# Turning the fetched rows of a mixture of experts: by way of DRAM and VectorE in place of TensorE

### What is the reference?

```python
scores = x @ Wr.T + br
w = softmax(scores); idx = top_k(scores + biases_N, 2); val = w[idx] / sum(w[idx])
for each expert n:                     # 8 experts, D = 512, H = 1024
    h = x @ Wl1[n] + bl1[n]            # 512 -> 2048
    y[n] = (silu(h[:, :H]) * h[:, H:]) @ Wl2[n] + bl2[n]
x = x + sum over the two chosen experts of val * y[n]
```

### What does the change do?

The fetched rows of steps 2 and later are stored to DRAM by one DMA, loaded back by four DMAs, one for each group of 32 partitions, so that block (a, c) of the rows lies where block (c, a) was, and turned in blocks of 32 x 32 by a VectorE transpose into one buffer, `x_turned_sb` (the tile `zeros`). ScalarE issues these DMAs, in quarters 2 and 3. VectorE's transpose stands behind quarter 0, and the split (`rows_hi`, `rows_lo`) behind quarter 1. `load_b1` moves from quarter 1 to quarter 3. The feature that ends up on a partition is numbered otherwise, so the rows of `Wl1` are reordered on the host and the turns that stay on TensorE read every fourth feature. Step 1's rows are still turned by TensorE.

```diff

     whole = rows // DMA * DMA
     return [(0, whole), (whole, rows)] if whole < rows else [(0, rows)]
+
+
+def features(rows, k):
+
+    return rows.rearrange("p (n k) -> p k n", k=KT)[:, k, :]


 def as_f32(ap):
...
                     pe.wait_ge(row_loaded[0], DMA)
                     bank = s_next("rows")
                     for kk in range(KT):
-                        last = pe.transpose(bank[:, P * kk:P * kk + P], rows[:, 0, P * kk:P * kk + P], ident[:, :])
+                        last = pe.transpose(bank[:, P * kk:P * kk + P], features(rows[:, 0, :], kk), ident[:, :])
                     last.then_inc(s_ready, 1)

                 def up(q, k0, k1):
...
                     choose(B - 1, B, part)


-def moe_phase(nc, sems, *, routing, places, experts, signals, h, w1, w2, b1, b2, ident, out):
+def moe_phase(nc, sems, *, x_fetched, routing, places, experts, signals, h, w1, w2, b1, b2, ident, out):

...
         g_sb = c.sb("e_g_sb", [P, 2, HC])
         g_hi = c.sb("e_g_hi", [P, 2, HT, P], F32R)
         g_lo = c.sb("e_g_lo", [P, 2, HT, P], F32R)
-        t_bank = [c.bank(f"e_t_bank{i}") for i in range(2)]
+        t_bank = c.bank("e_t_bank")
+        x_turned_sb = zeros
         g_bank = [c.bank(f"e_g_bank{i}") for i in range(2)]
         y_bank = [c.bank(f"e_y_bank{i}") for i in range(2)]
         u_bank = experts["banks"]
...
         w2hi_ready, w2_ready, xhi_ready, up_ready, b1_loaded = (signals[n] for n in ("w2hi_ready", "w2_ready", "xhi_ready", "up_ready", "b1_loaded"))
         c.sems += w1_loaded + w2_loaded + x_loaded + b1_loaded + [w1hi_ready, w1_ready, x_row_ready, w2hi_ready, w2_ready, xhi_ready, up_ready]
         t_ready = c.sem("e_t_ready")
+        x_stored, x_moved, x_turned = c.sem("e_x_stored"), c.sem("e_x_moved"), c.sem("e_x_turned")
         t_free = c.sem("e_t_free")
         b2_loaded = [c.sem(f"e_b2_loaded{i}") for i in range(2)]
         u_free = c.sem("e_u_free")
...

             @block.tensor
             def _(pe):
-                def turn(st, slot, uses):
-
-                    pe.wait_ge(x_loaded[slot], uses * DMA)
-                    pe.wait_ge(t_free, st + 1)
+                def turn_second():
+
+                    pe.wait_ge(x_loaded[1], DMA)
                     for k in range(KT):
-                        last = pe.transpose(t_bank[slot][:, P * k:P * k + P], x_in[:, slot, P * k:P * k + P], ident[:, :])
+                        last = pe.transpose(t_bank[:, P * k:P * k + P], features(x_in[:, 1, :], k), ident[:, :])
                     last.then_inc(t_ready, 1)

                 def up(st, q, slot):
...
                     last.then_inc(down_done, 1)

                 def step(st, i, k):
-                    turn(st + 1, (k + 1) % 2, use(i, k, 1))
                     for q in range(HCH):
                         n = (q + 2) // HCH
                         up(*ahead(st, q, 2), (k + n) % 2)
...

                 def last_step(st, i, k):

-                    pe.wait_ge(t_ready, st + 2)
-                    pe.sem_inc(t_ready, 1)
                     for q in range(HCH):
                         if q + 2 < HCH:
                             up(st, q + 2, k % 2)
...
                             pe.sem_inc(gT_ready, 1)
                         down(st, q, k % 2)

-                pe.sem_inc(t_ready, 2)
                 pe.sem_inc(up_ready, HCH)
                 pe.sem_inc(down_done, HCH)
                 pe.sem_inc(gT_ready, 2)
...
                 pe.matmul(rank, places["ones"][:, 0:QR], te(before[:, FIRST_TILES:TILES, :]), start=False, stop=True)
                 pe.matmul(total, places["ones"][:, :], before[:, TILES, :], start=True, stop=True).then_inc(rank_ready, 1)
                 turn_gated(0, 0)
+                turn_second()
                 step(0, 0, 0)
                 pe.wait_ge(table_ready, 1)
                 last = pe.value_load(step_table[0:1, LAST_AT:LAST_AT + 1], min_val=0, max_val=LOOPS - 1)
...

             @block.scalar
             def _(act):
-                def turn(st, slot):
-                    act.wait_ge(t_ready, st + 2)
-                    act.activation(xT_hi[:, slot, :, :], t_bank[slot][:, :].rearrange("p (k n) -> p k n", k=KT), ACT.Copy).then_inc(xhi_ready, 1)
+                def rows_hi(st, slot):
+                    if isinstance(st, int):
+                        act.wait_ge(t_ready, 1)
+                        turned = t_bank[:, :]
+                    else:
+                        act.wait_ge(x_turned, st - 1)
+                        act.wait_ge(up_ready, st * HCH)
+                        turned = x_turned_sb[:, :]
+                    act.activation(xT_hi[:, slot, :, :], turned.rearrange("p (k n) -> p k n", k=KT), ACT.Copy).then_inc(xhi_ready, 1)
+
+                def store_rows(slot, uses):
+
+                    act.wait_ge(x_loaded[slot], uses * DMA)
+                    act.dma_start(x_fetched[slot], x_in[:, slot, :]).then_inc(x_stored, DMA)
+
+                def move_rows(st, slot):
+
+                    act.wait_ge(x_stored, (st - 1) * DMA)
+                    for c in range(KT):
+                        act.dma_start(x_in[DH * c:DH * c + DH, slot, :].rearrange("i (a n) -> i a n", a=KT),
+                                      x_fetched[slot, :, P * c:P * c + P].rearrange("(a i) n -> i a n", a=KT)).then_inc(x_moved, DMA)

                 def silu(st, q):
                     act.wait_ge(g_done, st * HCH + q + 1)
...
                                 same_weights(st, q)
                         else:
                             same_weights(st, q)
-                        if q == 0:
-                            turn(st + 1, 1 - j)
                         if q == 1:
+                            rows_hi(st + 1, 1 - j)
+                        if q == 2:
+                            store_rows(j, use(i, k, 2))
+                        if q == HCH - 1:
+                            move_rows(st + 2, j)
                             load_b1(act, later, j)
                         if q == 2:
                             act.wait_ge(b2_loaded[j], use(i, k, 0) * DMA)
...
                 act.wait_ge(table_ready, 1)
                 run(act, step)
                 pairs = pairs_of(act)
+                act.wait_ge(x_moved, (pairs * 2 + 1) * (KT * DMA))
                 for j in range(2):
                     act.wait_ge(b1_loaded[j], (pairs + 2 - j) * DMA)
                     act.sem_inc(slot_turn, 1)
...
                     pool.tensor_copy(y_weight[:, j:j + 1], table_sb[:, bass.ds(spot, 1), 1]).then_inc(y_row_ready, 1)

                 def step(st, i, k):
-                    pool.wait_ge(t_ready, st + 2)
+                    pool.wait_ge(t_free, st + 3)
                     pool.sem_inc(fetch_turn, 1)
                     fetch(st + 2, k % 2)
                     rows_and_weights(st, i, k)
...
                     pool.sem_inc(fetch_turn, 1)
                     pool.indirect_dma_start(out, bass.IndirectOffsetOnAxis(ap=y_row[:, j:j + 1], axis=0), zeros[:, :], None,
                                             compute_op=ALU.add).then_inc(y_stored[j], DMA)
-                pool.wait_ge(t_ready, 2)
                 pool.sem_inc(fetch_turn, 1)
                 fetch(2, 0)
                 rows_and_weights(0, 0, 0)
...

             @block.vector
             def _(dve):
-                def turn(st, slot):
+                def turn_rows(st, slot):
+
+                    dve.wait_ge(x_moved, (st - 1) * (KT * DMA))
+                    dve.transpose(x_turned_sb[:, :].rearrange("p (k a i) -> p a k i", k=KT, a=KT),
+                                  x_in[:, slot, :].rearrange("p (a j k) -> p a k j", a=KT, k=KT)).then_inc(x_turned, 1)
+
+                def rows_lo(st, slot):
                     dve.wait_ge(xhi_ready, st + 1)
-                    dve.tensor_tensor(xT_lo[:, slot, :, :], t_bank[slot][:, :].rearrange("p (k n) -> p k n", k=KT),
+                    turned = t_bank[:, :] if isinstance(st, int) else x_turned_sb[:, :]
+                    dve.tensor_tensor(xT_lo[:, slot, :, :], turned.rearrange("p (k n) -> p k n", k=KT),
                                       as_f32(xT_hi[:, slot, :, :]), ALU.subtract).then_inc(t_free, 1)

                 def split_w1(st, q):
...
                             split_w1(st + 1, q)
                         with dve.Else():
                             same_weights(st + 1, q)
-                    if q == 0:
-                        turn(st + 1, (k + 1) % 2)
+                    if q == 0 and other is not None:
+                        dve.wait_ge(t_free, st + 3)
+                        turn_rows(st + 1, (k + 1) % 2)
+                    if q == 1:
+                        rows_lo(st + 1, (k + 1) % 2)

                 def finish(st, i, k):
                     j = k % 2
...
                 spots()
                 quarter(0, 0, 0, 3, None)
                 finish(0, 0, 0)
+                dve.wait_ge(y_stored[1], DMA)
                 run(dve, step)


...
```

(6 more changed lines are left out.)

### Where does the old version spend its time?

One profiled execution on the slowest core, in us unless ns is written; L12 is line 12 of the kernel. 1 busy time (PEld: TensorE's weight loads), 2 busy tenths in 40 slices (PEclk: granted clock), 3 DMA queues, 4 the chain that ended last, 5 costly groups with the idle time before them and its releaser, 6 DMA issues. The chain is left out here.

```text
span 1696.7 us, 34310 instructions
## 1 busy us (share of the span) xinstructions
PE 1640.5 (97%) x10815; PEld 1327.2 (78%) x10815; DVE 1060.8 (63%) x1873; ACT 745.8 (44%) x1341; POOL 756.3 (45%) x850
## 2 busy tenths in 40 slices
PE   9998999999999998999999999899999999999997
PEld 8886787888777776777777776678888888888876
DVE  6554566565566655978978987755464646436654
ACT  4334344344434424666665765524342424224442
POOL 3211433333333316898887866442451515215451
PEclk9999999999999997999999998999999999999999
DMA  8657665666666759787777775347655546356784
GB/s 247 222 203 216 183 194 171 193 201 196 178 200 197 178 160 187 187 195 179 167 172 174 167 167 181 104 121 242 204 161 161 177 143 206 104 152 200 232 260 108
DMA packets 192177, 309.19 MB, mean 182 GB/s; under 512 B 22229, under 2 KB 143799, under 8 KB 184113
## 3 DMA queue, kind: packets, MB, share of 16 engines
q1 hardware_dynamic: 172592, 227.04, 47.9%
q0 software_dynamic: 14720, 46.07, 11.1%
q10 hardware_dynamic: 4752, 34.61, 5.5%
HBM read 224.17 MB, written 83.47 MB: 181 GB/s over the span
## 5 line engine op out<-in xcount | busy, mean ns | idle before, releaser
L2163 ACT ACTIVATE a_prob<-a_st_bank 125x448 f32<-125x448 f32 x384 | 188.1, 548 | 154.7 <-PE a_st_bank L1982 147.6
L2256 DVE TENSOR_REDUCE part_max<-a_s_bank 112x1 f32<-112x500 f32 (+1 forms) x368 | 223.4, 668 | 49.0 <-PE a_s_bank L1962 40.3
L2994 DVE TENSOR_TENSOR e_u_sb<-o_or_u_bank,e_b_row 128x512 f32<-128x512 f32 x134 | 92.3, 689 | 223.8 <-PE o_or_u_bank L2731 222.2
L2729 PE MATMUL o_or_u_bank<-e_w_hi,e_xT_hi 128*128 128x512 f32 x520 | 207.2, 398 | 1.0 <-DVE e_w_lo L2987 0.4
L2731 PE MATMUL o_or_u_bank<-e_w_hi,e_xT_lo 128*128 128x512 f32 x520 | 204.6, 393 | 0.0
L2730 PE MATMUL o_or_u_bank<-e_w_lo,e_xT_hi 128*128 128x512 f32 x520 | 203.9, 392 | 0.0
L2811 ACT ACTIVATE e_g_hi<-e_g_bank 128x256 fp32r<-128x256 f32 x133 | 51.2, 385 | 341.7 <-PE e_g_bank L2738 341.7
L2911 POOL DMA_INDIRECT out<-l_rows,e_y_row x33 | 53.2, 1613 | 288.6 <-issue 146.2
L1022 POOL TENSOR_TENSOR m_prob_sum<-m_prob 112x224 f32<-112x224 f32 x128 | 93.9, 738 | 137.8 <-ACT m_prob L1264 130.0
L1805 POOL TENSOR_TENSOR a_part_sum<-a_prob 125x448 f32<-125x448 f32 x128 | 146.5, 1150 | 19.3 <-ACT a_prob L2163 18.9
L2887 POOL TENSOR_TENSOR e_w_lo<-e_w_raw,e_w_hi 128x1024 fp32r<-128x1024 f32 x28 | 102.1, 3657 | 48.2 <-ACT e_w_hi L2821 48.2
(11 more groups left out here) (436 smaller groups left out, 4282.9 us busy)
## 6 DMA issues: line engine op xcount, KB each, us to landing
e_w_raw<-L_ffn_Wl SPq DMA_DIRECT2D x96, 512.0 KB, 8.2
e_b_row<-L_ffn_bl ACTq DMA_DIRECT2D x33, 1024.0 KB, 5.2
m_c_in<-ctx POOLq DMA_DIRECT2D x12, 1000.0 KB, 6.5
v<-m_cv SPq DMA_DIRECT2D x48, 224.0 KB
a_v_sb<-v SPq DMA_DIRECT2D x32, 336.0 KB
m_q_st<-q SPq DMA_DIRECT2D x93, 112.0 KB, 3.0
m_k_st<-k SPq DMA_DIRECT2D x93, 112.0 KB, 3.0
first<-k SPq DMA_DIRECT2D x24, 375.0 KB, 5.4
```

The costliest lines, as they stand in the source:

```text
L2163: act.activation(prob[s % 2][:, hh, 2 * u:2 * u + 2, :], st_bank[n % SB][0:CR, 0:2 * S].rearrange("p (e q) -> p e q", e=2), ACT.Exp, scale ...
L2256: dve.tensor_reduce(out, scores, AX.X, ALU.max).then_inc(s_free, 1)
L2729: pe.matmul(out, xT_hi[:, slot, k, :], w_h, start=(k == 0), stop=False)
```

### How fast was the old version?

| | us |
|---|---|
| median time | 1696.1 |
| the profiled execution's own time | 1698.44 |
| its span in the profile | 1696.7 |
| TensorE busy, whole span | 1640.5 (97%) |
| from 1300 to 1400: TensorE / VectorE / ScalarE / GpSimd busy | 99.9 / 50.1 / 35.2 / 32.5 of 100 |
| from 1220 to 1238: DMA share and rate | 1.08 and 369 GB/s |
| TensorE's weight loads of the up-projection waiting for `xT_lo` | 3.7 in all, 7 times |
| `split_w1` on VectorE (L2987) | 63.9 in 28, four for each change of expert in the loop |

### What was expected?

TensorE was taken to set the time in the expert stage, its matmuls almost without a gap. 1696.1 + 19 (steps without new weights) + 33 (steps with) gave about 1749 us; predicted 1750, between 1727 and 1785.

### What happened to the run time?

Run time went up by 5.4%.

The changed kernel takes 1789.1 us (4 runs, 1786.9 to 1791.9), the kernel before beside it 1696.3: ratio 1.054, 95% interval 1.052 to 1.056. It is slower by 93 us. The profiled execution took 1786.9 us, its span is 1785.2 us.

What follows compares the result with a forecast made beforehand.

Steps and rivals of the forecast that it cites:

- VectorE's transpose: In steps with new weights, VectorE's new turn of the rows: estimated at 0.7 us from its other 512-wide operations.
- The saved turn: TensorE, expert stage: without the turn of the fetched rows, 0.45 us saved per step, 31 times: 14 us.
- Steps without new weights: TensorE's first up-projection in quarter 2 waits 1.2 us for the row split; less 0.45, 0.77 us lost; 25 steps: +19 us.
- Steps with new weights: Row split behind the next quarter's bias, gate and weight split: 5.1 us later, net 4.7, times seven +33 us.
- The subtraction of the rows: VectorE's subtraction splitting the turned rows: 0.68 us, added behind the new turn in steps with new weights.
- The DRAM way: Store and four loads back add little within ScalarE's and VectorE's idle time, tight around weight loads; so the range reaches further up.
- The other side: Row split ready before TensorE asks, so only the saved 14 us count: 1682 us; chance of faster 0.06.

### Why the direction was right and the time was not

**The main cause.** The changed kernel is 93 us slower (1789.1 against 1696.3) because the split of the turned rows into high and low part moved from behind quarter 0 to behind quarter 1 on ScalarE and VectorE. TensorE needs it at the start of quarter 2. The kernel before with only this move took 1773.4 us, 75 us more than without it; the changed kernel with the split at the start of quarter 1 took 1737.0 us, 52 us less. The two numbers differ because the costs overlap: a late split hides other lateness behind it. Most of the loss lies in the seven pairs of steps in which new expert weights come in: 76 us there, 14 us in the other 18 steps. The move alone brought 50 of the 76.

**The saved turn, forecast at 0.45 us a step: right in the steps without new weights.** With the early split these take 0.47 us less than before. In the kernel as changed this gain is given back at once as a wait. In the steps with new weights nothing of it came (below).

**Steps without new weights, forecast at a wait of 1.2 us and, less the saved turn, +0.77 us: right.** The pairs of steps show +0.72 us each, and +1.22 with only the place of the split moved and the turn still on TensorE. The wait was read from the profile before as a chain: end of the gate, then ScalarE's copy, then VectorE's subtraction, against the time of TensorE's next weight load.

**Steps with new weights, forecast at a 5.1 us later split and +4.7 us net, +33 us for seven: here the step failed.** The order of the work was right, the size was not. With the 0.77 us forecast for the other step of each pair, the seven pairs were to lose 38 us; they lost 76. These 38 us are nearly all of the 39 us by which the forecast of 1750 us was short, and they put the time above the stated upper end of 1785 us. In the pair looked at, 10.2 us were lost where the forecast comes to 4.7 + 0.77 = 5.5. The parts of the difference:

- The subtraction of the rows took 2.83 us and not 0.68: +2.15. The forecast took the length from a row in which it read a PSUM bank; now both operands lie in SBUF, and at its new place GpSimd's weight subtraction runs beside it. With GpSimd's work held back until the split was done, it took 0.69 us, and the seven pairs gained 14.0 us (the kernel 11). With the late place but the rows still in PSUM it took 0.68 us with GpSimd beside it. The Trainium skill says it in "SBUF — State Buffer", section "SBUF: two separate sides": VectorE and GpSimd share a pair of ports as an exclusive lock, which a VectorE operation with two SBUF inputs contends for against a GpSimd operation that reads SBUF. These three traces agree (2.83, 0.69 and 0.68 us).
- VectorE's transpose took 1.09 us where 0.7 was estimated from other operations 512 elements wide: +0.39.
- After the gap TensorE ran at its lower level (granted clock 0.50, 1.2 GHz) for ten matmuls, one every 0.43 us and not 0.23: +2.0, which the forecast had left out.
- To the other side, the forecast counted the row subtraction twice: it took the end of the weight split (1236.74) from a step in which the subtraction at its old place still stood ahead of it and held VectorE from 1232.31 to 1232.91, and added 0.68 at the new place: -0.6.
- It took 0.4 us off for the saved turn. Counted from `y_sb`, the output rows with which VectorE ends the step before, the split ended after 15.98 us (1236.30 to 1252.28) where it had ended after 8.96 (1224.03 to 1232.99), 7.0 later with the turn gone; 5.1 - 0.6 + 2.15 + 0.39 is 7.0 too, with nothing to take off: +0.4. The loads back, which ScalarE issues just before, took what the turn gave: ScalarE's first operation in this step, the high part of the gated product, began 3.39 us after `y_sb`, against 3.21 before and 2.74 with the store and the loads left out. Leaving them out did not shorten this pair all the same (46.3 us): the split came 0.6 us sooner, but the low clock then lasted for twelve matmuls.
- The other step of the pair lost 1.2 us (15.22 against 14.05) and not 0.77: +0.4. The cause of this stays open.

These come to 4.7 us, as 10.2 - 5.5 does.

**The DRAM way, forecast to add little: right here, and only here.** Without the store and the four loads the changed kernel took 1781.6 us, 7.5 us less. Most of it is one gap of 4.93 us in which TensorE waited for the gated product, because ScalarE was held by its DMAs: without them this pair of steps took 5.0 us less. With the split early the same removal was worth 25 us (1737.0 to 1712.3; 22 with each against the kernel before beside it). The late split had covered this second cost.

**The other side, 1682 us, if the split were ready in time: not reached.** With the split early the kernel still took 1737.0 us, and with the DRAM way gone as well 1712.3 us against 1695.9 before. In the steps with new weights the split was still late: TensorE stood 1.86 to 1.95 us in each of the seven even in the last of these kernels, behind VectorE's transpose and ScalarE's copy, and in six of the seven the low clock followed. That these are the whole of the remaining 16 us is not shown.

### What carries over to other kernels?

When work moves to another place in an engine's fixed order, set the time at which its result is needed against the end of the chain before it, take the moved work out of that chain at its old place, and do this apart for the rare heavy steps: seven pairs of 16 made most of the loss here. When the source of an operation moves from PSUM to SBUF, or the operation moves beside another engine's work, its old duration no longer holds; look who runs beside it at the new place. To a gap of TensorE add the stretch at low clock that may follow (2.0 us behind one of 7.59 us, 1.5 us behind one of 1.95 us), and when one wait is removed, expect the next: the DRAM way was worth 7.5 us behind the late split and 22 to 25 us without it.

### What did the runs show of the hardware?

- A VectorE subtraction of 128x512 fp32 took 0.69 us alone and 2.83 us beside a GpSimd subtraction when both of its inputs were in SBUF, and 0.68 us beside one when an input was in PSUM. GpSimd's subtraction of 128x1024 took 3.82 us beside VectorE's weight and row subtractions and 2.36 us after them.
- A VectorE transpose of 128x512 fp32 in blocks of 32x32, reading every fourth element, took 1.09 us.
- After gaps of 4.45, 6.94 and 7.59 us TensorE's matmuls of 512 columns came every 0.43 us, not 0.23, twelve, twelve and ten of them. After gaps of 0.91 and 1.17 us they came at full speed. After a gap of 1.95 us the first four came at full speed and the next eight at 0.43 us or near it; of seven gaps of 1.86 to 1.95 us six were followed by such a stretch.
- The four loads back on ScalarE's queue took 0.45 us each to issue (1.79 to 1.85 us for four).
